# A convolution step whose two rows of taps ahead of the rows-and-logits matmuls replace one

## The diff under test

The second row of taps moves from behind the rows-and-logits matmuls to ahead of them. The matmuls, their operands, the buffers and all waits are the same ones; only TensorE's order changes.

```diff
                 if is_pair(i):
                     conv(i, u, g, 0)
+                    conv(i, u, g, 1)
                 if is_pair(i1):
                     pe.wait_ge(xn_ok, min(i * NG + g + LEAD + 1, NP * NG))
                     wait(pe, x1_sb, i1 * NG + g1)
                     rows_and_logits(i1, g1)
                 if is_pair(i):
-                    conv(i, u, g, 1)
                     conv(i, u, g, 2)
                 if is_pair(ib):
                     wait(pe, x1_sb, i * NG + g)
                     spread(ib, ub, gb)
```

## The program it belongs to

```python
def conv_part(x):                      # x is already normalized over channels
    y = silu(conv2d(x, W_cv1, b_cv1))              # 1x1
    a, m = y[:, :64], y[:, 64:]
    gate = top2(softmax(m.mean(axis=(2, 3)) @ W_r.T + b_r))     # 2 of 4 experts per image
    exp_out = [silu(conv2d(m, W_exp[e], b_exp[e])) for e in range(4)]   # 3x3, 64 -> 64
    moe = sum(gate[:, e] * exp_out[e] for e in range(4))
    return silu(conv2d(concat([a, m, moe]), W_cv2, b_cv2))      # 1x1

x = x + conv_part(_ln_c(x))
t = _to_tokens(x)                      # 25600 tokens of 128
n = _ln_t(t)
w, i = top_k(n @ Wg + bg, 2)           # 2 of 8 experts per token
t = t + sum(softmax(w)[e] * (gelu(n @ W1[e] + b1[e]) @ W2[e] + b2[e]) for e in i)
return _from_tokens(t, x)
```

## The kernel as it stood

| what | value |
|---|---|
| time, median of 3 runs | 1360.91 us |
| lowest run | 1358.88 us |
| time of the profiled execution | 1359.56 us |
| its span in the profile | 1357.8 us |
| TensorE matmuls busy | 1206.9 us, 89% |
| VectorE busy | 931.2 us, 69% |
| ScalarE busy | 769.9 us, 57% |
| GpSimd busy | 758.2 us, 56% |
| granted TensorE clock, 200 to 440 us | 1.00 |

### Profiler output for the unedited kernel

One profiled execution on the slowest core, in us unless ns is written; L12 is line 12 of the kernel. 1 busy time (PEld: TensorE's weight loads), 2 busy tenths in 40 slices (PEclk: granted clock), 3 DMA queues, 4 the chain that ended last, 5 costly groups with the idle time before them and its releaser, 6 DMA issues. The chain is left out here.

```text
span 1357.8 us, 23478 instructions
## 1 busy us (share of the span) xinstructions
PE 1206.9 (89%) x6422; PEld 919.5 (68%) x6422; DVE 931.2 (69%) x2579; ACT 769.9 (57%) x1386; POOL 758.2 (56%) x874
## 2 busy tenths in 40 slices
PE   3399999999999885289999999999499999999994
PEld 2266666666666553168888888887388888888883
DVE  4737777776755656457777777777277777777773
ACT  1135454645546434257777777776376777777773
POOL 4310745745263366126676677667256667666766
PEclk9699999999999988589999999999799999999997
DMA  9723355443231222867797868584355767646550
GB/s 350 244 76 96 124 183 165 171 118 105 76 102 48 69 85 83 329 234 248 225 317 262 295 228 290 158 277 156 141 178 198 252 222 242 228 164 217 187 175 12
DMA packets 88321, 248.85 MB, mean 183 GB/s; under 512 B 37444, under 2 KB 37716, under 8 KB 79024
## 3 DMA queue, kind: packets, MB, share of 16 engines
q1 hardware_dynamic: 56560, 168.88, 38.3%
q0 software_dynamic: 31680, 79.01, 16.0%
HBM read 216.02 MB, written 89.91 MB: 225 GB/s over the span
## 5 line engine op out<-in xcount | busy, mean ns | idle before, releaser
L828 ACT ACTIVATE h<-psM,wset 128x512 f32<-128x512 f32 x456 | 300.7, 686 | 206.9 <-PE psM L550 206.7
L550 PE MATMUL psM<-xh,wset 128*128 128x512 f32 x912 | 371.8, 408 | 5.8 <-DVE xl L1181 5.8
L1193 DVE TENSOR_TENSOR hl<-h,hh 128x1024 fp32r<-128x1024 f32 x228 | 279.4, 1225 | 116.7 <-ACT hh L834 112.8
L508 POOL DMA_INDIRECT first_rows<-xr,idx x200 | 196.4, 982 | 219.6 <-DVEq L1062 162.0
L529 POOL DMA_INDIRECT second_rows<-xg x228 | 241.0, 1057 | 80.5 <-issue 80.3
L533 POOL DMA_INDIRECT out<-xg x228 | 237.6, 1042 | 82.1 <-issue 82.1
L550 PE MATMUL psM<-yp,wcur 64*128 64x320 f32 x1440 | 219.3, 446 | 12.9 <-DMA wcur<-wexp 12.9
L550 PEld LDWEIGHTS psM<-xh,wset 128*128 128x128 f32 x912 | 172.7, 189 | 43.4 <-DVE xl L1181 7.5
L550 PE MATMUL psT<-hh,wset 128*128 128x512 f32 x456 | 185.4, 407 | 1.0 <-DVE hl L1193 1.0
L550 PE MATMUL psG<-hh,wset 128*128 128x512 f32 x456 | 184.8, 406 | 1.0 <-DVE hl L1193 1.0
L550 PEld LDWEIGHTS psM<-yp,wcur 64*128 64x128 f32 x1440 | 134.2, 189 | 75.8 <-issue 14.3
(11 more groups left out here) (149 smaller groups left out, 1775.2 us busy)
## 6 DMA issues: line engine op xcount, KB each, us to landing
wset<-w_split SPq DMA_DIRECT2D x114, 1026.5 KB
xg<-first_rows SPq DMA_DIRECT2D x57, 520.0 KB, 4.8
xg<-second_rows SPq DMA_DIRECT2D x57, 520.0 KB, 3.7
x0T<-xc SPq DMA_DIRECT2D x40, 320.0 KB, 4.2
xt<-x SPq DMA_DIRECT2D x7, 1600.0 KB, 8.5
first_rows<-blank SPq DMA_DIRECT2D x9, 520.0 KB, 3.9
second_rows<-blank SPq DMA_DIRECT2D x9, 520.0 KB, 4.1
wcur<-wexp SPq DMA_DIRECT2D x32, 144.0 KB, 3.1
```

The source lines that it names most:

```text
L508: pool.indirect_dma_start(rows[0], bass.IndirectOffsetOnAxis(ap=idx[:, u, t:t + 1], axis=0), xr[:, u, t, 0:ROWW], None).then_inc(scat[u][g ...
L550: return pe.matmul(o, l, r, start=start, stop=stop)
L828: act.activation(h[:, c, :], psM[:, c, :], ACT.Gelu, bias=bias(t, c)).then_inc(h_ok, 1)
L1193: dve.tensor_tensor(hl[:, t.two, a:a + 2, :], h[:, a:a + 2, :], hh[:, t.two, a:a + 2, :].bitcast(F32), ALU.subtract).then_inc(hl_ok, 1)
```

## Measured

Run time went down by 0.82%.

The changed kernel takes 1349.16 us (median of 4 runs, 1347.51 to 1350.74) against 1360.95 us before (median of 4 runs: three of 1358.88 to 1360.98 us, and one of 2348.06 us whose cause is not known); the ratio, taken without that run, is 0.9918, with a 95% interval of 0.9898 to 0.9938. The profiled execution took 1348.29 us, with a span of 1346.5 us, so 11.3 us less than the span before (1357.8 us).

The account below looks back on a forecast made before the run. The prediction took TensorE to bound the first stage, with the wait for VectorE's residual its only regular hole, and the second stage to keep its length. The sum was 1360.9 - 12.5, about 1348 us, range 1343 to 1357 us.

Parts of the forecast that it names:

- a wait covered by one more row of taps: First stage, TensorE: rows-and-logits' wait for VectorE's residual, 12.9 us in 13 steps; about 12.5 us leave the path.
- A row is worth about 1.75 us of cover: Taps ahead of rows-and-logits: the residual gets 1.75 us more, covering twelve of thirteen waits and all but 0.35 us of the longest.
- ScalarE's copy of the rows ends before the last row of taps: Behind rows-and-logits: the copy, 0.72 us, ends about 0.8 us before the remaining row of taps, 1.75 us.
- The way to the other side that the prediction named: Copy behind late normalizations of 2 to 4 us: 1.3 us more in three steps of eight pairs, 31 us, about 1379 us.
- No new wait of size: Behind rows-and-logits: statistics end roughly 2 us after it, before the spread is through; VectorE's norm product is hardly later.

## Looking back

### Why the prediction was right, and what its sum left out

The forecast was 1348 us (1343 to 1357), and the kernel takes 1349.16 us against 1360.95, 0.9918 of the time before (0.9898 to 0.9938). Its mechanism, a wait covered by one more row of taps, is what the runs show. That the number came so near is partly luck, as two terms were left out that nearly cancel.

**The main cause.** The rows-and-logits matmuls waited for VectorE's residual in 13 steps of the first stage, 12.9 us in all up to 480 us, since one row of taps (1.89 us) was too little cover when VectorE was still choosing experts (for tokens in 12 of the steps, for images in one). With two rows ahead the wait is 0.7 us in two steps. This is shown from both sides. With two rows ahead in only those 13 steps the kernel took 1349.65 us, as with the full change; with two rows in all other steps and one in these it took 1363.32 us, 1.0019 of the time before (1.0008 to 1.0030), and its 13 waits were still 13.0 us. And with the taps untouched, but VectorE's residual issued inside the choice of experts, ahead of the last two operations that mark the second expert, rather than behind the whole choice, it took 1346.83 us, 0.9906 of the time before (0.9889 to 0.9922), with 2.8 us of waits left. A rival explanation, that the order of the matmuls itself is quicker, is refuted by the kernel with two rows in all other steps: there the stretch from the second step to the last pair's third group took 413.25 us, before the change 413.27.

**A row is worth about 1.75 us of cover, so twelve waits go whole and 0.35 us of the longest stays.** Right in kind and nearly in size: of the 2.12 us 0.51 stayed, and 0.21 us came up one step later. The removed waits are 12.9 - 0.7 = 12.2 us against 12.5 forecast.

**ScalarE's copy of the rows ends before the last row of taps, so the spread doesn't wait.** Right: in the step read for it the copy ends 1.05 us before the taps (259.49 against 260.54). With all three rows ahead, so that none is behind rows-and-logits, the spread waited 0.83 us in 31 steps, and the kernel took 1374.97 us (one run). So one row is what the spread needs, and the second row was free to move. The way to the other side that the prediction named, ScalarE's copy queueing behind its normalizations (about 1379 us), didn't come. Before the change such a normalization, 3.94 us long, held the copy back by up to 0.57 us in steps of the long stretch other than the last pair's; with the later start of rows-and-logits it ends at least 0.4 us before the copy can begin, and the copy starts 0.03 us behind rows-and-logits in every step.

**No new wait of size.** This step failed. It was read in the middle of the stage, and in the last pair of images the order of things is another. There the ranking matmuls (`psK<-cnt`, which number each expert's tokens) wait at the end of a step for the choice of experts of the group whose rows-and-logits the same step did, and that chain begins at rows-and-logits (copy, statistics, choice). A later rows-and-logits makes all of it later. The changed kernel, TensorE in the last steps:

```profile
489.54 0.33 PE L550 MATMUL psK<-cnt,before 128*128 128x176 bf16 x1 [3.50 <-DVE cnt L1038]
...
490.56 4.58 PE L550 MATMUL psM<-yp,wcur 64*128 64x320 f32 x24
495.07 1.43 PE L550 MATMUL psT<-wf,z 128*128 128x136 f32 x10
...
505.01 0.22 PE L550 MATMUL psK<-cnt,before 128*128 128x96 bf16 x1 [2.70 <-DVE cnt L1038]
...
505.30 5.19 PE L550 MATMUL psM<-yp,wcur 64*128 64x320 f32 x24
```

Before, these two waits were 2.60 and 1.06 us (a third one, for the last choice behind `cv2`, went the other way, from 3.67 to 2.93 us). The three waits grew by 1.8 us in sum, and the matmuls at a lower clock behind them cost 0.3 us more than before. The last three steps took 46.31 us in place of 44.24, so 2.1 us of the gain was given back. With one row kept there, and two rows only where they were needed, they took 44.17 us. With two rows there and in all steps that had not waited they took 48.17 us: the waits were as long as with the change, but the two blocks of taps behind the first two took 1.9 us more in sum. So the loss is shown, and its size is not the same in every execution.

**What the sum also left out** is the clock, the other way. The longest wait before, 2.12 us, was followed by a slower TensorE. The kernel before, two lines of its timeline and the stretch 180 to 184 us (columns as in the table of stretches):

```profile
179.55 2.20 PE L550 MATMUL psT<-wf,z 128*128 128x136 f32 x10 [2.12 <-DVE z L996]
181.68 4.33 PE L550 MATMUL psM<-yp,wcur 64*128 64x320 f32 x24
```

```profile
180.00:184.00 4.00, 4.00 (x21) 3.03 (x21) 3.58 (x14) 0.75 (x2) 2.76 (x4) 0.58 0.31 85
```

Rows-and-logits took 2.20 us where 1.40 is usual, and the two rows of taps 4.33 us where 3.50 is, at a granted clock of 0.58 of full speed. That is 0.80 + 0.83 = 1.6 us besides the wait. With two rows ahead in all other steps this wait was again 2.12 us, and the same two groups behind it took 2.30 and 4.22 us; behind the wait of 1.77 us they took 1.40 and 3.50. After the change the same rows-and-logits took 1.40 us, and the granted clock was 1.00 from 178 to 184 us. The Trainium skill, "TensorE: Matmul & The Clock Gate", Part 1, says that the default state is throttled and that activity releases it; the case agrees, as in the changed kernel 0.50 (the 1.2 GHz level) was granted from 490 to 492 us behind the 3.50 us stop, and 1.00 from 494 to 498 us, the 2.4 GHz level, once matmuls ran again:

```profile
490.00:492.00 2.00, 2.00 (x13) 1.37 (x12) 1.73 (x6) 0.00 (x0) 1.39 (x3) 0.50 0.18 67
...
494.00:498.00 4.00, 4.00 (x32) 2.77 (x28) 0.70 (x4) 0.74 (x1) 2.90 (x4) 1.00 0.29 102
```

With the waits the clock gives 12.2 + 1.6 = 13.8 of the 14.3 us by which the stretch from the second step to the last pair's third group became shorter (413.27 to 398.93 us). The other 0.5 us is in the same steps: eleven of the thirteen became shorter by 0.03 to 0.05 us more than their wait (one went from 12.93 to 11.78 us, 1.15, where the wait was 1.11). What that rest is stays open. The two omitted terms, 1.6 and 2.1 us, nearly cancelled, which is why the total came out so near.

**What VectorE's order does.** The Trainium skill, "DVE: scalar operands, raw-bit mode, write accounting and state across instructions", section "Flops that outlive an instruction", says that the queue of VectorE is one in-order queue. The trace agrees: in the kernel before, the residual's input was ready at 238.00 us and it started at 239.38, behind the last operations of the choice of experts. Putting the whole choice behind the residual gave nothing (1361.16 us, ratio 1.0008, 0.9996 to 1.0019): the 13 waits became 6, of 13.1 us in sum, as the next chain of statistics now stood ahead of the next residual. Placing the residual within the choice, which puts other work off by no more than its 0.83 us, took the waits down to 2.8 us.

### What to carry to other kernels

When a matmul group waits for another engine in some steps only, look at what that engine was doing when its input became ready: here a dependent chain of 1.5 us fitted under a row of taps of 1.89 us, and most waits came from another job ahead in its queue. Either put more independent matmuls ahead of the waiting group, as long as the work behind it stays covered by what is left (one row here, none costs 0.5 us a step), or slip the one short operation into the long job; moving the long job whole may only move the wait. And check the last iterations apart, since there the same edit can lengthen the chain that it shortens elsewhere.

### What the runs showed of the hardware that was not expected

In the early pairs VectorE's residual, 0.82 to 0.90 us elsewhere, took 1.71 us once while GpSimd ran its subtraction on two SBUF tensors, which accounts for 0.9 us of the second-longest wait (1.77 us); the operation on `cnt` ahead of it, 0.59 us against 0.23 in later pairs, accounts for some 0.35 more, and 0.53 us is usual at this place. The kernel before, 202 to 206 us:

```profile
202.77 0.61 POOL L475 CAST w_hi<-w_raw 128x512 fp32r<-128x512 f32 x1 [2.85 <-DMA w_raw<-wffn]
202.88 0.59 DVE L1038 CAST cnt<-gt 128x160 bf16<-128x160 f32 x1
203.47 1.26 POOL L477 TENSOR_TENSOR w_raw<-w_raw,w_hi 128x512 fp32r<-128x512 f32 x1
203.70 1.71 DVE L996 TENSOR_TENSOR z<-z,x0T 128x640 f32<-128x640 f32 x1
...
205.55 0.70 PE L550 MATMUL psT<-wf,z 128*128 128x136 f32 x4 [1.77 <-DVE z L996]
```

GpSimd's operation ends at 204.73, the residual 0.68 us later, so it was as if the residual had hardly moved before that. In the kernel with two rows in the 13 waiting steps an operation of 0.17 us took 1.13 us (189.22 to 190.35) beside the same GpSimd operation (189.05 to 190.33). In the kernel before, an operation of the statistics that stand ahead of the longest wait took 1.13 us in the same way (170.59 to 171.72, beside 170.40 to 171.69). The Trainium skill, "SBUF — State Buffer", section "SBUF: two separate sides", says that VectorE and GpSimd share one pair of ports as an exclusive lock, which a VectorE operation with two SBUF inputs needs against a GpSimd operation that reads SBUF, and that the loser blocks fully; the case agrees with that in these three places. No run took GpSimd's work away, so this share of the waits is read from the traces and not tested.
